# Adding a bias row on GpSimd in the routing stage, or by an accumulating transfer in the expert stage

**Profile.** How to read it: one execution, slowest core, us unless ns; L and a number is a source line. 1 busy time by engine, 2 the same in 40 slices (tenths; PEclk the granted TensorE clock), 3 DMA queues, 4 the chain that set the end, 5 groups by cost and what they waited for, 6 DMA issues and landing times. The chain is left out here.

```text
span 742.9 us, 9841 instructions
## 1 busy us (share of the span) xinstructions
PE 630.8 (85%) x3424; PEld 344.9 (46%) x3424; DVE 291.8 (39%) x616; ACT 444.4 (60%) x504; POOL 160.7 (22%) x162
## 2 busy tenths in 40 slices
PE   5999798939999999999999896540699999999970
PEld 2435474512222222222222475430589889988870
DVE  3399768810000000000000277882265565555530
ACT  2343346739998999999999532110448756575520
POOL 4450000000090000000000124677102123323432
PEclk9999999969999999999999998655699999999995
DMA  8240004786796182653800111101955652551122
GB/s 265 94 143 0 1 0 170 135 206 98 236 260 95 33 119 34 85 73 46 118 12 5 43 57 43 50 28 38 178 164 135 163 143 43 160 161 24 22 28 28
DMA packets 48506, 69.43 MB, mean 93 GB/s; under 512 B 7097, under 2 KB 32861, under 8 KB 48430
## 3 DMA queue, kind: packets, MB, share of 16 engines
q1 hardware_dynamic: 38510, 55.57, 31.9%
q0 software_dynamic: 9968, 13.50, 9.4%
HBM read 42.36 MB, written 23.72 MB: 89 GB/s over the span
## 5 line engine op out<-in xcount | busy, mean ns | idle before, releaser
L736 ACT ACTIVATE probs<-scores 128x1024 f32<-128x1024 f32 x256 | 241.4, 1031 | 25.1 <-PE scores L743 17.5
L750 PE MATMUL acc<-probs,vg 128*32 128x512 f32 x1024 | 136.2, 604 | 0.5 <-ACT probs L736 0.5
L720 DVE COPY ost<-acc 128x512 f32<-128x512 f32 x16 | 11.1, 691 | 245.6 <-PE acc L750 245.6
L1303 PE MATMUL ps_h<-xp,w1p 128*128 128x512 f32 x384 | 92.2, 400 | 2.5 <-DVE xp L1215 2.5
L1322 PE MATMUL ps_y<-w2p,hp 128*128 128x256 f32 x672 | 80.7, 280 | 3.1 <-DVE hp L1231 1.6
L1189 POOL DMA_INDIRECT out_rows<-ye,tok x32 | 57.1, 1786 | 120.2 <-DMA out_rows<-ye,tok 89.9
L1303 PEld LDWEIGHTS ps_h<-xp,w1p 128*128 128x128 f32 x384 | 73.0, 192 | 19.4 <-issue 2.9
L1322 PEld LDWEIGHTS ps_y<-w2p,hp 128*128 128x128 f32 x672 | 78.7, 188 | 4.1 <-DVE hp L1231 4.0
L743 PE MATMUL scores<-group_operands 102*128 102x512 bf16 x256 | 68.5, 392 | 14.0 <-PEq L233 12.6
L1271 ACT ACTIVATE stage<-ps_h 128x512 f32<-128x512 f32 x64 | 38.1, 596 | 67.2 <-PE ps_h L1303 54.6
L743 PE MATMUL scores<-ka,qa 102*128 102x512 bf16 x256 | 66.5, 382 | 0.0
(11 more groups left out here) (190 smaller groups left out, 731.7 us busy)
## 6 DMA issues: line engine op xcount, KB each, us to landing
raw<-in_w SPq DMA_DIRECT2D x16, 1024.0 KB, 9.4
slot_rows<-fill POOLq DMA_DIRECT2D x32, 130.0 KB, 2.8
xin<-slot_rows SPq DMA_DIRECT2D x8, 520.0 KB, 3.7
q_parts<-xT_sb SPq DMA_DIRECT2D x4, 768.0 KB, 3.5
k_parts<-somaT SPq DMA_DIRECT2D x4, 768.0 KB, 7.7
group_operands<-q_parts SPq DMA_DIRECT2D x24, 128.0 KB
group_operands<-k_parts SPq DMA_DIRECT2D x24, 128.0 KB
qa<-q_parts SPq DMA_DIRECT2D x24, 128.0 KB
```

Of the source, the lines that this page charges most:

```text
L736: nc.scalar.activation(probs[:, t % 2, h, :], sc[n % 3][:, :], ACT.Exp).then_inc(exped, 1)
L750: last = nc.tensor.matmul(acc[32 * h:32 * h + 32, 512 * half:512 * half + 512], vg[i][:, t, HD * h:HD * h + 32], probs[:, t % 2, h, 512 * ...
L1303: last = nc.tensor.matmul(ps_h[:, f % 4, :], w1p[i][:, u, k, f * P:(f + 1) * P], xp[i][:, w, k * CAP:(k + 1) * CAP], start=(n == 0), stop= ...
```

**Timings so far.**

| what | value |
|---|---|
| time, median of 3 runs | 745.59 us (744.46 to 747.05) |
| span of the profiled execution | 742.9 us |
| PE busy | 630.8 us (85%) |
| ACT busy | 444.4 us (60%) |
| DVE busy | 291.8 us (39%) |
| POOL busy | 160.7 us (22%) |
| L1179, the bias transfer: size, issue to landing | 2048.0 KB, 20.0 us |
| L849, the four stores of x1: size, issue to landing | 512.0 KB each, 2.9 us |
| L890, dispatch, 32 issues | 34.4 us busy, 1074 ns each |
| L1189, scatter of results, 32 issues | 57.1 us busy, 1786 ns each |

**Task.**

```python
# x: (2, 1024, 256), the rows after the attention block
h = layernorm_adapter(x, itok_B_0_6, ...)          # L0_cond2: adapter and layer norm
# L0_ffn: top-2 of 8 experts, capacity 512 slots for each
scores = softmax(h.reshape(-1, 256) @ w_router)
y = einsum('ecf,efh->ech', gelu(einsum('ech,ehf->ecf', xb, w1)), w2)
out = zeros((T, hs)).at[src].add(flat_w[order][:, None] * yv)
x = x + (out.reshape(sl, bs, hs) + bias)
```

**Patch.** GpSimd gets one more tensor_tensor for each chunk (`out_bias`), which adds the bias row to `xr` once the transposes of that chunk have read it and `xbu` is written. It stands ahead of `rows(w)` in GpSimd's order. SyncE's stores of `xr` wait for it in place of x1. The transfer at the start of block d and the wait behind it go.

```diff
--- before.py
+++ after.py
@@ -826,6 +826,7 @@
 
     w_d, w_r = g.w_d, g.w_r
     nm_ok, yn_ok = sem("neg_mean_ok"), sem("y_normed")
+    ob_ok = sem("out_bias_ok")
     cst, dch = sem("c_constants"), sem("dve_c_chain")
     full = sem("ps_c_full")
     x1_ok, xbu_ok, t1_ok, z_ok, y_ok, rows_ok, biased, t2_ok, lg_ok, dl_ok, ex_ok, ch_ok, slot_ok, disp, outd, off_ok = (
@@ -845,7 +846,7 @@
         def _(sp):
             store_group(sp, g, NG // 2 - 1, 1)
             for c in range(CH):
-                sp.wait_ge(x1_ok, c + 1)
+                sp.wait_ge(ob_ok, c + 1)
                 sp.dma_start(g.out[c * TC * P:(c + 1) * TC * P, :].rearrange("(t p) e -> p t e", p=P),
                              xr[:, tl(c), :]).then_inc(outd, 16)
             sp.wait_ge(disp, 16 * 2 * NT)
@@ -877,8 +878,16 @@
                 pool.wait_ge(rows_ok, c + 1)
                 p.tensor_tensor(drow[:, tl(c), 0:E], drow[:, tl(c), 0:E], bias, ALU.add).then_inc(biased, 1)
 
+            def out_bias(c):
+
+                pool.wait_ge(xbu_ok, c + 1)
+                pool.wait_ge(full, step["t1", c] + 1)
+                p.tensor_tensor(xr[:, tl(c), :], xr[:, tl(c), :], g.rows_sb[:, 2:3, :].to_broadcast([P, TC, E]),
+                                ALU.add).then_inc(ob_ok, 1)
+
             for w in range(CH + 1):
                 if w < CH:
+                    out_bias(w)
                     rows(w)
                 if w == 0:
                     continue
@@ -1141,7 +1150,7 @@
     ps_y = s.enter_context(nc.psum_tensor("ps_y", [P, ST * E], F32))
     xl, wl = g.xl, g.wl
     tr, hid, yp, yc, sel = sem("x_transposed"), sem("hidden_ready"), sem("y_ready"), sem("y_weighted"), sem("weights_selected")
-    biased, added, sums, dch = sem("bias_added"), sem("rows_added"), sem("expert_summed"), sem("dve_d_chain")
+    added, sums, dch = sem("rows_added"), sem("expert_summed"), sem("dve_d_chain")
     gel, hhi, hlo = sem("gelu_done"), sem("hidden_high"), sem("hidden_low")
     whi, wlo, xhi, xlo = g.whi, g.wlo, sem("x_high"), sem("x_low")
 
@@ -1176,9 +1185,6 @@
             nc.gpsimd.memset(start_sb[:, 2:3], 0.0).then_inc(sums, SUM0)
             pool.wait_ge(sums, SUM0)
 
-            pool.dma_start(g.out[0:N, :].rearrange("(t p) e -> p t e", p=P), g.rows_sb[:, 2:3, :].to_broadcast([P, NT, E]),
-                           accum_op=ALU.add).then_inc(biased, 16)
-            pool.wait_ge(biased, 16)
             nc.gpsimd.memset(start_sb[:, 3:4], 0.0).then_inc(yc, YC0)
 
             for e in range(NE):
```

**Predicted.** It took the routing stage to end with GpSimd's back-to-back dispatch and the expert stage to be bound by TensorE. Terms 0.4 + 2.4 + 2.4 - 1.5 = +3.7 us, taken as +3.3, gave 748.9 us, range 746.4 to 750.6.

**After the run.** About level: a run takes 0.47% more time than it did.

The changed kernel takes 748.78 us (median of 20 runs, 745.35 to 753.31) against 745.29 us (median of 20 runs) before: a ratio of 1.0047, 95% interval 1.0029 to 1.0066. Times the time before, that is 3.5 us more, interval 2.2 to 4.9 us.

What follows compares the result with a forecast made beforehand.

Steps and rivals of the forecast that it cites:

- The first two adds: Routing stage: the first finds GpSimd idle and VectorE nearly so; the second may hold up VectorE's short chain by 0.4 us.
- The third add: Between dispatch of chunk 0 and gain of chunk 2: holds the one-hot sum, counts and slots of chunk 1 by 2.4 us.
- The fourth add: Ahead of chunk 3's gain: slots come late too, the 1.74 us gap before chunk 2's dispatch stays, and 2.4 us is added.
- The step that failed: Start of expert stage: without the transfer, the 1.54 us wait at ps_y goes and 1.5 us of its 20 us come back.
- bound by TensorE: Expert stage: TensorE sets its length, being busy almost to its end once ps_y starts.
- That slip: VectorE may slip an instruction between two GpSimd operations, so +3.3 us was taken in place of the sum of +3.7 us.

**Why the prediction was right, and in which step it was wrong.**

The main cause: in the routing stage VectorE works out, in many tiny instructions, which expert and slot each row goes to, and GpSimd's dispatch waits for the slots. Those of them that copy, cast, scale or read two operands in SBUF stood still while GpSimd computed on 128x1024 values from SBUF, about 2.36 us for each operation. Two of the four added operations fall on that chain. They make the stage 4.29 us longer (101.11 to 105.40 us), and the kernel 3.5 us (2.2 to 4.9). With the same four adds and the last two put where VectorE does work that isn't held, the kernel took 743.53 us in place of 748.78, and the stage 101.23 us. With the last two adds left out, the stage took 101.11 us, as before.

- **The first two adds** were forecast at nothing and 0.4 us. They cost next to nothing: with these two alone the stage took 101.11 us, as before. The second falls beside VectorE's batch statistics, which took 1.41 us as they did before, so only 0.07 us of the following chain were held.
- **The third add**, between the dispatch of chunk 0 and the gain of chunk 2, was forecast to hold the one-hot sum of chunk 1, and its slots with it, for 2.4 us. The start of that sum moved from 475.12 to 477.72 us, which less the 0.31 us that the cast ahead of it came late already (470.11 for 469.80) is 2.29 us. Right.
- **The fourth add**, ahead of the gain of chunk 3, was forecast at 2.4 us, with the gap of 1.74 us ahead of the dispatch of chunk 2 staying, since the slots would be late too. The gap stayed at 1.74 us, and this dispatch came 4.82 us later than before, against 2.61 us for the one ahead of it: 2.21 us more. Right.
- **One difference is not the adds' doing**: one of the later dispatch instructions, which run beside VectorE's large weight subtractions, took 2.48 us where it took 2.95, so that the last dispatch was only 4.39 us later. The same instruction took 2.95 us with both the adds and the transfer and 2.49 us with neither. Compared like with like, the adds make the stage 4.56 us longer with the transfer there (105.67 against 101.11 us) and 4.53 us longer without it (105.40 against 100.87).
- **The step that failed** is the one on the transfer: that TensorE "is then busy almost to its end, so 1.5 us of the transfer's 20 us come back". TensorE did start its first ps_y without the wait of 1.54 us, but nothing of it reached the end. The end of the expert stage is set by the chain of scatters, each waiting for the last one's landing. The first of them starts 13.5 us after TensorE's first product with w1 (`ps_h`) is done, whether the transfer is there (13.49 us before, 13.48 with adds and transfer) or not (13.49 and 13.50 in the other four kernels): it waits for ScalarE and VectorE to split the next expert's weights. The kernel with only the transfer removed took 744.76 us, ratio 1.0001 (0.9970 to 1.0032), which by itself couldn't tell 1.5 us from nothing; it is the traces that show where the first scatter stands.

Where TensorE's lead went can be read in the changed kernel. TensorE's first wait for VectorE within its products with w2 (`ps_y`) ended at 642.44 us, against 663.18 us before, one expert earlier. VectorE, in turn, stood waiting for GpSimd's memset behind each expert's scatters. Among the waits from 530 to 600 us that wait was 0.5 us in the kernel before and 2.6 us in the changed one (columns: sum, number, longest):

```profile
DVE tok L1224 <- POOL start_sb L1200: 2.6, 1, 2.6
```

So a busy share of TensorE near 1.0 in that stage was read as "bound by TensorE", while the page before, in its chain that ended last, gave 19% of the span to DMA, all of it the scatters of results, and 6% to PE. The changed kernel's page, in the second line here, has the same picture:

```profile
DMA 19%; DVE 10%; PE 6%; issue 6%; POOL 2%; ACT 1%; POOLq 0%; DVEq 0%; ACTq 0%
...
DMA 19%; DVE 9%; issue 6%; PE 5%; POOL 2%; ACT 1%; POOLq 0%; DVEq 0%; ACTq 0%
```

That the total came out so close is partly luck, because terms of opposite sign were off: 5.2 us for the adds, of which the stage showed 4.29, and -1.5 us for the transfer, where the stretch to the first scatter showed -0.19 us, and ps_h alone was 0.28 us shorter in that trace (13.16 us for 13.44), so nothing is left for the removed wait. The terms added up to +3.7 us, of which +3.3 us was taken, since VectorE might slip an instruction between two GpSimd operations; the medians give +3.5 us. That slip is real but small: the third and fourth adds cost 2.29 and 2.21 us for 2.4. The rest between +4.1 us on the way to the first scatter and +3.5 us lies within the interval of the times, and no run here says more about it.

The Trainium skill, page "SBUF — State Buffer", section "Who interferes with whom", says that VectorE and GpSimd share one pair of SBUF ports as an exclusive lock. By that section, VectorE's copies, casts and tensor_scalar when they run in a two-port mode, and its instructions with two SBUF inputs beside a GpSimd operation that reads SBUF, contend for it, and the one that comes second blocks; an instruction with one SBUF input outside those modes doesn't contend. The traces agree: the cast (5.11 us), the copy (5.36 us), a tensor_scalar (2.00 us, in the kernel with the last two adds ahead of the first dispatch) and one of the two one-hot compares of SBUF operands (2.33 us, where the other took 0.19) were held; the batch statistics (1.41 us for four) and an add with an operand in PSUM (1.22 us) were not. That the held copies ran in a two-port mode is not shown by any run here.

**What to carry to other kernels.**

Moving work to an idle engine is not free when its operations hold up another engine that is on the path: look at the tiny instructions of the engine beside it. Where one takes 2 us in place of 0.2 and the next stage waits for it, a further operation can cost nearly its whole length, as the two did here (2.29 and 2.21 us of 2.36). Put the added operations where the neighbour reads PSUM or waits; in this kernel the order alone was worth about 5 us (743.53 against 748.78 us), or 4.2 us in the stage by the traces (101.23 against 105.40). And a wait that is taken away counts only if what it released sets the end: follow the chain back from the last instruction, also where an engine looks fully busy.

**What the runs showed of the hardware.**

Two GpSimd operations that ran without a gap held VectorE over both; the gain does wait for the normed rows, but these had long been there. In the changed kernel the add (470.52 to 472.88 us) and the gain (472.82 to 475.17 us) were one block of 4.65 us for the cast, which took 5.11 us. Between the gain and the bias, which waits for the gain's semaphore, there are 0.08 us, and there VectorE got through: the cast ended, and the first of the two compares ran in 0.19 us; the second was held for 2.33 us.

It goes the other way too. While VectorE subtracted 128x2048 values in the kernel before (two operations of 2.28 us, from 501.09 us), two of GpSimd's dispatch instructions took 2.95 and 1.90 us, where the others took 0.97 us. Each of the two ended 0.85 us after the subtraction beside it. All six traces have such a pair, ending 0.83 to 0.86 us after the subtractions; the first of the pair took 2.95 us where it began 0.18 to 0.19 us into the subtraction and 2.48 or 2.49 us where it began 0.64 to 0.66 us into it. That VectorE held them was not tested by itself.
